# Two of layer 2's four softplus passes on GpSimd, and the last pass moved behind item 15

### What is the reference?

```python
h = relu(adj @ x @ gcn_w + gcn_b)
h = layernorm(h) * ln_g + ln_b
xz = h @ w_in                       # 8192 x 512
xc, z = xz[:, :256], xz[:, 256:]
u = silu(causal_conv4(xc) + conv_b)
dbc = u @ w_xp
dt = softplus(dbc[:, :8] @ w_dt + b_dt)
B, C = dbc[:, 8:24], dbc[:, 24:]
dA = exp(dt[:, :, None] * -exp(A_log))
dBu = dt[:, :, None] * B[:, None, :] * u[:, :, None]
# per row t: hst = dA[t] * hst + dBu[t];  ys[t] = hst @ C[t]
out = x + ((ys + u * D_skip) * silu(z)) @ w_out
```

### What does the change do?

The exponential on ScalarE signals by a semaphore of its own. VectorE's first pass (1 + e - 1) moves one step earlier, between the scans of item 13 and that item's product with C. GpSimd does the next two passes: e minus that result, at the start of its step 14, and the sum with the logarithm, at the start of its step 15. VectorE's last pass, which writes dt, moves behind the scans of item 15, directly before dtu = dt * u.

```diff
-    NORM, CONV, PARTS, SOFT = 1 + VARIANCE - 1 + NEWTON, H * TAPS, 5, 3
+    NORM, CONV, PARTS, SOFT = 1 + VARIANCE - 1 + NEWTON, H * TAPS, 5, 0
-    A_OWN = 8
+    A_OWN = 7
...
+                if k == 14 and prep_in(g):
+                    pool.wait_ge(low_ready, g)
+                    nc.gpsimd.tensor_tensor(low[:, :, :], sig[:, :, :], low[:, :, :], ALU.subtract
+                                            ).then_inc(low_diff, 1)
+                if k == 15 and prep_in(g):
+                    pool.wait_ge(low_diff, g)
+                    pool.wait_ge(soft_ready, g)
+                    nc.gpsimd.tensor_tensor(low[:, :, :], low[:, :, :], zr[:, :, :], ALU.add).then_inc(soft_sum, 1)
+
                 if k and items_in(g) and not tail(g):
                     add_item(g, par, k - 1)
...
             if k == 13:
-                act.wait_ge(a_own, A_OWN * (g - 1) + 7)
-                exp_minus(sig[:, :, :], sig[:, :, :])
+                act.wait_ge(a_own, A_OWN * g)
+                nc.scalar.activation(sig[:, :, :], sig[:, :, :], ACT.Exp, scale=-1.0).then_inc(soft_exp, 1)
             if k == 14:
-                act.wait_ge(a_own, A_OWN * g)
+                act.wait_ge(soft_exp, g)
                 nc.scalar.activation(zr[:, :, :], sig[:, :, :], ACT.Ln, bias=1.0).then_inc(soft_ready, 1)
...
-            if (k, last) == (15, False):
-
-
-                dve.wait_ge(soft_ready, g)
-                chain(nc.vector.tensor_scalar(low[:, :, :], sig[:, :, :], 1.0, 1.0, ALU.add, ALU.subtract), o + 1)
-                chain(nc.vector.tensor_tensor(low[:, :, :], sig[:, :, :], low[:, :, :], ALU.subtract), o + 2)
-                chain(nc.vector.tensor_tensor(low[:, :, :], low[:, :, :], zr[:, :, :], ALU.add), o + 3)
-
+            if (k, last) == (14, False):
+
+                dve.wait_ge(soft_exp, g)
+                nc.vector.tensor_scalar(low[:, :, :], sig[:, :, :], 1.0, 1.0, ALU.add, ALU.subtract
+                                        ).then_inc(low_ready, 1)
+            if (k, last) == (15, True):
+
+                dve.wait_ge(soft_sum, g)
                 after(dve, da_ready, H * K * (g - 2))
                 nc.vector.scalar_tensor_tensor(out=dt[:, 1 - par], in0=conv[:, :, :], scalar=0.0,
                                                in1=low[:, :, :], op0=ALU.max, op1=ALU.add).then_inc(dt_ready, 1)
-            if (k, last) == (15, True):
                 dve.wait_ge(dt_ready, g)
```

More of the change, by code:

```diff
@@ L680, in layer2 @@
     dt_arg = sem("dt_arg")
+    soft_exp = sem("soft_exp")
+    low_ready = sem("low_ready")
+    low_diff = sem("low_diff")
     soft_ready = sem("soft_ready")
+    soft_sum = sem("soft_sum")
     dt_ready = sem("dt_ready")
```

### What did one profiled run look like?

The page is one execution under the profiler, slowest core; times in us unless marked ns, Lnnn a source line. Parts: engine busy times, 40 slices in busy tenths (PEclk is TensorE's granted clock), DMA queues, the critical chain, the costliest instruction groups (busy, mean ns, idle before and its releaser), DMA issues.

```text
span 3306.4 us, 44525 instructions
## 1 busy us (share of the span) xinstructions
PE 3149.7 (95%) x14016; PEld 1877.9 (57%) x14016; DVE 2830.2 (86%) x2872; ACT 2523.5 (76%) x2988; POOL 791.0 (24%) x604
## 2 busy tenths in 40 slices
PE   4999999999999999999999999999999999999975
PEld 4655565556555655656555555555555555565422
DVE  7988888888888888850289999999999999999987
ACT  5899999999999999974566666666666666666643
POOL 5400000000000000000034443344444444344445
PEclk7999999999999999999999999999999999999978
DMA  7566666666666666646555555555555555555300
GB/s 225 162 203 201 193 203 193 195 191 204 192 194 192 205 194 201 199 147 204 167 168 168 159 172 167 163 161 167 173 160 168 159 171 173 160 154 171 96 7 10
DMA packets 310914, 561.18 MB, mean 170 GB/s; under 512 B 12105, under 2 KB 46418, under 8 KB 310738
## 3 DMA queue, kind: packets, MB, share of 16 engines
q1 hardware_dynamic: 310738, 559.07, 57.1%
HBM read 550.64 MB, written 8.39 MB: 169 GB/s over the span
## 4 chain that ended last, share of the span: by engine, by line
PE 40%; issue 22%; ACT 18%; DVE 12%; POOL 6%; SPq 1%; DMA 1%; DVEq 1%; ACTq 0%; POOLq 0%
PE ps_layer L469 13%; PE ps_layer L1129 10%; ACT edge L274 7%; ACT edge L268 7%; PE ps_layer L457 6%; PE ps_layer L1115 6%; POOL y L770 5%; DVE hs L1064 4%; DVE hc L1074 2%; ACT edge L260 2%; DVE conv L991 1%; DVE adj_slot L336 1%; PE ps_layer L1172 1%; PE ps_layer L1188 1%; PE ps_layer L1199 1%
## 5 line engine op out<-in xcount | busy, mean ns | idle before, releaser
L934 ACT ACTIVATE whole<-ps_layer 128x512 f32<-128x512 f32 x1024 | 555.4, 593 | 603.0 <-PE ps_layer L1115 602.5
L469 PE MATMUL ps_layer<-edge,msg 128*128 128x512 f32 x2048 | 938.1, 602 | 34.7 <-DVE yt L348 33.3
L1129 PE MATMUL ps_layer<-whole,h 128*128 128x512 f32 x2048 | 968.6, 595 | 0.0
L770 POOL TENSOR_TENSOR y<-y,hc 128x1024 f32<-128x1024 f32 x224 | 529.4, 2363 | 861.0 <-DVE hc L1074 860.6
L342 DVE SCALAR_TENSOR_TENSOR edge<-edge 128x2048 f32<-128x2048 f32 x256 | 599.9, 2343 | 155.4 <-ACT edge L274 155.2
L1064 DVE TENSOR_TENSOR_SCAN hs<-da,state,ps_layer 128x512 f32<-128x512 f32 x512 | 625.6, 1263 | 3.5 <-ACT da L918 3.5
L469 PEld LDWEIGHTS ps_layer<-edge,msg 128*128 128x128 f32 x2048 | 375.7, 193 | 419.2 <-issue 417.6
L336 DVE SCALAR_TENSOR_TENSOR adj_slot<-adj_slot 128x2048 f32<-128x2048 f32 x256 | 590.5, 2307 | 17.4 <-DMA adj_slot<-in_adj_dram 16.3
L1115 PEld LDWEIGHTS ps_layer<-ident,adj_slot 128*128 128x128 f32 x4096 | 479.7, 141 | 209.7 <-issue 182.8
L457 PEld LDWEIGHTS ps_layer<-ident,adj_slot 128*128 128x128 f32 x4096 | 465.3, 142 | 179.4 <-issue 87.3
L268 ACT ACTIVATE edge<-ps_layer 128x1024 f32<-128x1024 f32 x512 | 515.1, 1099 | 38.7 <-PE ps_layer L457 37.9
(11 more groups left out here) (106 smaller groups left out, 1712.3 us busy)
## 6 DMA issues: line engine op xcount, KB each, us to landing
adj_slot<-in_adj_dram SPq DMA_DIRECT2D x512, 1024.0 KB, 5.3
x_both<-in_x_dram SPq DMA_DIRECT2D x16, 256.0 KB, 6.2
out_dram<-x_both SPq DMA_DIRECT2D x16, 256.0 KB, 6.1
og<-out_dram SPq DMA_DIRECT2D x16, 256.0 KB, 6.1
out_dram<-og SPq DMA_DIRECT2D x16, 256.0 KB, 6.0
b_bc<-in_L_gnn_B_dram SPq DMA_DIRECT2D x1, 512.0 KB, 15.6
w_in_sb<-in_L_gnn_w_in_dram SPq DMA_DIRECT2D x1, 256.0 KB
w_out_sb<-in_L_gnn_w_out_dram SPq DMA_DIRECT2D x1, 128.0 KB
```

Of the source, the lines that this page charges most:

```text
L469: ins = nc.tensor.matmul(acc, msg[:, j, :], edge[:, k % EDGES, b * GR:(b + 1) * GR], start=(j == 0), stop=(j == N // P - 1))
L770: nc.gpsimd.tensor_tensor(v, v, hc[:, k % 2], ALU.add).then_inc(y_added, 1)
L934: nc.scalar.activation(whole[:, k % 2, b, :], bank(b % 2), ACT.Identity).then_inc(kept, 1)
L1129: ins = nc.tensor.matmul(acc, h2[:, j, :], whole[:, k % 2, b, :], start=first, stop=last)
```

### What were the times without the change?

| what | value |
|---|---|
| median of 3 runs | 3311.54 us |
| profiled execution, its own time | 3308.16 us |
| its span | 3306.4 us |
| mean granted TensorE clock, share of full speed | 0.977 |
| busy in the whole span: TensorE, VectorE, ScalarE, GpSimd | 3149.7, 2830.2, 2523.5, 791.0 us |
| one group of layer 2, 2276.39 to 2380.81 us | 104.42 us |
| busy in that group: TensorE, VectorE, ScalarE, GpSimd | 103.66, 98.86, 68.29, 44.38 us |

### Faster or slower?

Faster: a run takes 0.69% less time than it did.

The change makes the kernel faster: 3288.11 us, the median of 8 runs (3282.97 to 3295.44), against 3315.19 us for the kernel before in 8 runs (3301.76 to 3320.04). The ratio is 0.9931 with a 95% interval of 0.9914 to 0.9948: 23 us less by the ratio, 17 to 29 by its interval. The two medians lie 27 us apart, but the median before was 3311.54 us in its first 3 runs and 3311.57 us in 21 later ones, so some 4 us of these 27 are the spread of that kernel.

A forecast was written before the change was run, and what follows sets the result against it. TensorE was taken to bound the kernel, with only its waits for VectorE counting. 12 to 15 us off the groups plus 2 us off the tail gave 3296 us, range 3283 to 3312.

The forecast's parts named there:

- That TensorE holds the pace: Steady groups of layer 2: TensorE's path sets the end, so a lighter VectorE is worth only the time TensorE waits for it.
- The size: TensorE's waits behind the softplus should nearly all vanish: about 0.9 us visible a group, perhaps 1.1 with the hidden part.
- That GpSimd's sum would be there before item 15's scans are done: Softplus passes moved to GpSimd: their sum should be ready before item 15's scans on VectorE are done.
- The new wait of VectorE for the exponential: VectorE's early wait for ScalarE's exponential, which ends at 2271.57 us, just when that item's scans end: costs little.
- the later dt: dt, written later by VectorE, delays ScalarE by under 1 us, which ScalarE has to spare.
- The 12 to 15 us of the groups: Gain over the 14 groups with both a product and items, from the vanished waits: 12 to 15 us.
- 2 us of the tail: Tail, where a pass beside a GpSimd pass took 3.25 us instead of 1.23: 2 us more gain allowed.
- The way to slower: Moved passes meet dt and dtu as in the tail, each growing 2 us; item 0 waits; 3340 us; slower 0.09.

### Why was the prediction right, and which term was too small?

**The main cause** is that TensorE no longer waits for scans behind the softplus. In the steady part TensorE's own work fills a group (103.2 to 103.8 us of busy time at full granted clock, before and after), and VectorE mattered only where its scans came later than TensorE's next spreading of C (a short product that TensorE makes for each of a group's 16 scan items, and that may start only when a scan of the item before is done). With two passes gone from VectorE, and the last one moved behind the last item's scans, those waits fell from 10.8 to 2.0 us in 1300 us, and a group at full clock went from 104.75 to 103.66 us. The 15 groups between the first and the last accumulator copy took 15.5 us less. Three kernels show it from three sides:

- With the new order of the passes but all four on VectorE, the kernel took 3313.44 us against 3311.57 us for the kernel before in that series, ratio 1.0007. The order by itself moves the wait to the next item; it removes none.
- With the two passes on GpSimd but the last pass put back before item 15, it took 3311.2 us, ratio 0.9994. VectorE then waits 2.25 us in a group for GpSimd's sum (27.0 us in 12 waits), nearly all of the 2.46 us that it was spared.
- With the repair of the rounding left out on both engines, it took 3285.79 us, ratio 0.9924, against 0.9931 for the change. More relief for VectorE did not shorten the steady groups (104.00 us against 103.66 us).

So each half of the change alone gains nothing, and both together do. The first two of these kernels keep VectorE's first pass one step earlier, as the change does; what that is worth by itself was not measured.

**That TensorE holds the pace, so that only its waits count:** right. 2.46 us a group came off VectorE, and about 1.1 us a group came off the time.

**The size, 0.9 us visible a group and perhaps 1.1 with the part under modelled matmul ends:** right, at the upper end. Measured are 1.09 us at clock 1.00 and 1.15 us at 0.98. The distance between spreadings of C, here in a group without the loop's turn (its jump back, once in two groups), gives the full wait: 6.18 and 6.03 us became 5.62 and 5.64 us, 0.95 us in all, where the visible waits at the same two places were 0.39 and 0.21 us.

**That GpSimd's sum would be there before item 15's scans are done:** right in the steady part. The sum ends at 2064.25 us, and VectorE asks for it at 2067 us. The new wait of VectorE for the exponential came to 1.4 us in 9 waits over 1300 us. A wait of ScalarE for the later dt does not show in these 1300 us.

**The 12 to 15 us of the groups plus 2 us of the tail, 3296 us in all:** the direction and the term of the groups were right: 15.5 us between the first and the last accumulator copy. 3288.11 us lies inside the range of 3283 to 3312. The mis-sized term is the tail: 2 us allowed, 5.5 us measured in the profiled executions (176.46 to 171.00 us). The prediction counted there only the 2 us by which one pass was stretched beside GpSimd. But all four passes stood on VectorE between item 14's scans and item 15's first product, from 3215.66 to 3222.05 us, 6.4 us in all, and VectorE is busy 150.9 of the tail's 176.5 us:

```profile
3222.05 1.29 DVE L1057 TENSOR_TENSOR ps_layer<-dtu,ps_layer 128x512 f32<-128x512 f32 x2
```

After the change none of them stands there, and item 15's first product follows item 14's scans at once. Counted from the last accumulator copy, item 14's scans start 2.1 us later than before (85.50 against 83.36 us), item 15's 4.3 us earlier (89.03 against 93.30), and the end comes 5.5 us earlier. The 15.5 us that the prediction took off thus became 20.1 us in the two profiled spans and 23 us by the ratio; the last 3 us can't be put to one stretch.

**The way to slower, dt and dtu (dt times u, the pass behind it) each stretched by 2 us beside GpSimd's work:** it happens to dt and to VectorE's first pass, and only in the tail; dtu kept 1.23 us. This is the timeline of the tail after the change:

```profile
3196.77 2.36 POOL L785 TENSOR_TENSOR whole<-hs,whole 128x1024 f32<-128x1024 f32 x1
...
3197.66 2.02 DVE L1045 TENSOR_SCALAR xc<-sig 128x1024 f32<-128x1024 f32 x1 [1.23 <-ACT sig L917]
...
3200.80 2.44 DVE L1076 TENSOR_TENSOR_SCAN hs<-da,state,ps_layer 128x512 f32<-128x512 f32 x2
...
3203.16 1.26 DVE L1069 TENSOR_TENSOR ps_layer<-dtu,ps_layer 128x512 f32<-128x512 f32 x2
...
3207.88 2.34 POOL L785 TENSOR_TENSOR whole<-hs,whole 128x1024 f32<-128x1024 f32 x1
3207.95 3.35 DVE L1051 SCALAR_TENSOR_TENSOR dt<-conv,xc 128x1024 f32<-128x1024 f32 x1 [1.18 <-POOL xc L811]
```

The first pass takes 2.02 us instead of 0.69, and the last one 3.35 us instead of 1.20: it begins just behind a GpSimd pass of 2.34 us and ends 1.08 us after that pass. In the steady groups the GpSimd passes run beside VectorE's products and scans that take one input from PSUM, and those keep their time (1.22 us for the product with C beside GpSimd's sum). The last pass keeps 1.20 us there, since GpSimd has just finished.

The Trainium skill, page "SBUF — State Buffer", section "Who interferes with whom", says that a VectorE instruction with two inputs in SBUF contends with a GpSimd instruction that reads SBUF, and that one with at most one input there, outside the two-port modes, does not. The trace agrees with the first half: 3.35 against 1.20 us for the pass with two inputs in SBUF. It agrees with the second for the product that has one input in PSUM, 1.22 us unchanged. The first pass has one input in SBUF too and was stretched all the same (2.02 against 0.69 us); by that rule it would have to run in a two-port mode, which no run here shows.

Leaving the three passes out shortens the tail from 171.00 to 162.4 us. Of these 8.6 us, 3.1 are there by item 3's scans, long before the tail's softplus, where sixteen short products of TensorE took 3.5 us at the higher clock instead of 5.9 us at the lower one (granted 0.96 and 0.50); 2.4 stand between the scans of items 13 and 14, where VectorE's first pass was. So in the tail the passes that the change keeps cost some 2 to 3 us and not 8.6. How much of that is stretching and how much GpSimd's own time was not separated.

### What carries over to other kernels?

Where two engines are both near full, find the one that never rests and count only its waits for the other: here 2.46 us of VectorE's work were worth 1.1 us a group, and more relief was worth nothing in the steady groups. Where the other engine sets the pace, as VectorE nearly does in the tail, count every pass that stands in its way (6.4 us), not only the stretched one. Moving a pass to an idle but slower engine paid here only with what needs its result moved far enough behind; with the consumer left in place, the wait for the slower engine (2.26 us) used up the work that was saved. Read a hidden wait from the distance between two equal instructions of the bounding engine, not from the idle time that the profile shows before one of them.

### What did the runs show of the hardware that was not expected?

**TensorE's granted clock falls for a few microseconds inside some groups.** In the group from 1759.56 to 1864.70 us of the kernel after, the windows view shows it at the higher of its levels (2.4 GHz, granted 1.00) up to 1771 us, then at 0.52, the lower level (1.2 GHz) for nearly all of 3 us:

```profile
1759.56:1771.00 11.44, 11.44 (x55) 6.99 (x53) 11.11 (x12) 6.27 (x11) 8.56 (x8) 1.00 0.56 176
1771.00:1774.00 3.00, 3.00 (x13) 2.48 (x13) 0.87 (x1) 1.25 (x3) 0.00 (x0) 0.52 0.00 0
```

TensorE had just done sixteen short products of `gcn_b_row` and `gcn_w_sb` in a row, from 1768.04 us on. The transposes behind them took 1.91 us:

```profile
1770.95 0.65 PE L1154 MATMUL ps_layer<-gcn_w_sb,at 128*128 128x128 f32 x2
1771.39 1.91 PE L1127 MATMUL ps_layer<-ident,adj_slot 128*128 128x128 f32 x8
...
1775.76 1.04 PE L1127 MATMUL ps_layer<-ident,adj_slot 128*128 128x128 f32 x8
```

The same eight transposes take 1.04 us at full clock. In the next group the same sixteen products, from 1873.18 us on, are followed by transposes of 1.04 us at 1876.42 us. The fall happens in some groups and not in others, before and after the change alike, and costs such a group about 1.6 us (105.29 against 103.66 us after). Which groups it strikes was not explained; a comparison of single groups has to go by equal clock.

**VectorE loses time at the loop's turn, and more when it comes there earlier.** Before the first product of an inner loop round it stood 0.94 to 1.10 us before the change, 1.44 to 2.02 us after it, and 2.08 to 2.67 us with the three passes left out, with no releaser shown for most of them. At the first of these turns it was done 0.3 us behind the accumulator copy, 2.1 us ahead of it and 2.9 us ahead of it. So a part of the time won there did not reach the next item. Why it stands there stays open.
